# Moving the fill of the second attention's score pipeline into the projection ahead of it

**Profiler page.** One profiled execution on the slowest core, in us unless ns is written; L12 is line 12 of the kernel. 1 busy time (PEld: TensorE's weight loads), 2 busy tenths in 40 slices (PEclk: granted clock), 3 DMA queues, 4 the chain that ended last, 5 costly groups with the idle time before them and its releaser, 6 DMA issues. The chain is left out here.

```text
span 2009.8 us, 37042 instructions
## 1 busy us (share of the span) xinstructions
PE 1919.6 (96%) x10600; PEld 878.8 (44%) x10600; DVE 1602.7 (80%) x2356; ACT 1282.8 (64%) x2470; POOL 408.0 (20%) x781
## 2 busy tenths in 40 slices
PE   7989999999999999899999898999999999999997
PEld 4533333333333333377777553333333333333344
DVE  5388999999989998167777648989998999989834
ACT  2327777777777777733333232777777777777753
POOL 1100000000000000134443200000354064245413
PEclk9969999999999999989999895999999999999999
DMA  7631111221111121000000053121122111112002
GB/s 269 201 83 35 42 33 34 42 48 34 38 37 34 35 53 32 1 1 1 0 0 0 24 146 74 36 42 33 34 40 50 34 35 40 34 34 51 9 2 84
DMA packets 82938, 93.27 MB, mean 46 GB/s; under 512 B 38960, under 2 KB 51898, under 8 KB 82874
## 3 DMA queue, kind: packets, MB, share of 16 engines
q1 hardware_dynamic: 81920, 91.70, 19.4%
q10 hardware_dynamic: 960, 0.85, 0.1%
HBM read 60.49 MB, written 32.01 MB: 46 GB/s over the span
## 5 line engine op out<-in xcount | busy, mean ns | idle before, releaser
L879 ACT ACTIVATE scratch<-psum 128x512 f32<-128x512 f32 x2048 | 1068.9, 604 | 371.5 <-PE psum L801 370.5
L909 DVE TENSOR_REDUCE minus_max<-psum 128x1 f32<-128x1024 f32 x1024 | 1205.5, 1219 | 118.2 <-PE psum L757 115.1
L801 PE MATMUL psum<-q_stack,k_stack 50*128 50x512 f32 x2048 | 799.1, 465 | 1.3 <-DVE minus_max L909 0.4
L757 PE MATMUL psum<-k_stack,q_stack 48*128 48x512 f32 x2048 | 690.4, 451 | 28.1 <-DVE z_res L926 12.7
L757 PEld LDWEIGHTS psum<-k_stack,q_stack 48*128 48x128 f32 x2048 | 315.5, 191 | 556.5 <-DVE minus_max L909 478.0
L781 PE MATMUL psum<-scratch,v_group 128*32 128x512 f32 x4096 | 547.1, 606 | 6.8 <-ACT scratch L864 1.7
L801 PEld LDWEIGHTS psum<-q_stack,k_stack 50*128 50x128 f32 x2048 | 332.9, 185 | 163.9 <-ACT scratch L879 159.0
L724 POOL TENSOR_TENSOR max_parts<-turned,zeros 128x32 fp32r<-128x32 f32 x64 | 16.1, 252 | 873.7 <-DVE turned L915 873.7
L781 PEld LDWEIGHTS psum<-scratch,v_group 128*32 128x32 f32 x4096 | 82.4, 108 | 142.2 <-issue 73.9
L1324 DVE SCALAR_TENSOR_TENSOR scratch<-psum,v_res,scratch 128x256 f32<-128x256 f32 x256 | 108.9, 477 | 26.0 <-PE psum L1097 10.3
L1095 PE MATMUL psum<-k_stack,x_pieces 128*128 128x512 f32 x256 | 107.4, 419 | 1.8 <-DVE x_pieces L1332 1.8
(11 more groups left out here) (145 smaller groups left out, 1388.9 us busy)
## 6 DMA issues: line engine op xcount, KB each, us to landing
q_stack<-q_parts SPq DMA_DIRECT2D x384, 64.0 KB, 2.1
k_stack<-k_parts SPq DMA_DIRECT2D x192, 128.0 KB, 4.2
q_parts<-scratch SPq DMA_DIRECT2D x16, 1024.0 KB, 4.2
k_parts<-scratch SPq DMA_DIRECT2D x8, 1024.0 KB, 4.4
x_res<-in_x SPq DMA_DIRECT2D x8, 512.0 KB, 6.9
q_stack<-max_parts SPq DMA_DIRECT2D x256, 4.0 KB
out<-x_res SPq DMA_DIRECT2D x8, 512.0 KB, 2.9
expert_w_sb<-in_expert_w SPq DMA_DIRECT2D x2, 1024.0 KB
```

The source lines that it names most:

```text
L757: ins = pe.matmul(m.psum[:, S_BANK + 2 * slot + kh, :], m.q_stack[rows, half_r % 4, pair, t * P:(t + 1) * P], m.k_stack[rows, half_r // 2 ...
L801: pe.matmul(m.psum[:, bank, :], m.k_stack[rows, r // 2 % 2, h // 2, s * P:(s + 1) * P], m.q_stack[rows, r % 4, h // 2, :], start=True, sto ...
L879: act.activation(probs[s % P_SLOTS][:, h, :], m.psum[:, st_ring(r, i)[0], :], ACT.Exp, scale=SCALE).then_inc(exp_done, 1)
L909: dve.tensor_reduce(m.minus_max[:, par, unit:unit + 1], banks, AX.XY, ALU.max, negate=True).then_inc(item_done, 1)
```

**Starting point.**

| what | before |
|---|---|
| time, median of 3 (lowest to highest) | 2013.17 us (2012.33 to 2014.37) |
| the profiled execution: time, span | 2011.57 us, 2009.8 us |
| busy: PE, DVE, ACT, POOL | 1919.6, 1602.7, 1282.8, 408.0 us |
| granted TensorE clock, mean | 0.971 of full speed |
| second projection, first transpose to last V product | 1137.2 to 1206.3 us |
| fill of layer 1's attention, first unit to first transposed score | 1211.9 to 1242.4 us |

**Computes.**

```python
x = x + _layernorm(_L0_attn_ref(_layernorm(x), ...))
x = x + _layernorm(_L0_ffn_ref(_layernorm(x), ...))
x = x + _layernorm(_L1_attn_ref(_layernorm(x), Wq, Wk, Wv))
x = x + _layernorm(_L1_ffn_ref(_layernorm(x), ...))

def _L1_attn_ref(x, Wq, Wk, Wv):
    q = (x @ Wq.T).reshape(B, S, NH, DK).transpose(0, 2, 1, 3)
    k = x @ Wk.T
    v = x @ Wv.T
    dist = softmax(einsum('bhqd,bkd->bhqk', q, k) * scale, axis=-1)
    return einsum('bhqk,bkd->bhqd', dist, v).transpose(0, 2, 1, 3).reshape(B, S, DIM_V)
```

**Modification.** In layer 1 the 24 units of the fill are computed inside the projection, six in each of the chunks 4 to 7, at fixed places between its matmuls and VectorE operations. They use one score slot, banks 0 and 1, so that a unit's matmuls wait for the reduction before. To make room the transposes move to banks 2 and 3, Q to 4 and 5, and K and V have one bank each (6 and 7). The first loads of q_stack and k_stack move from the projection's end to its chunks 2, 3 and 5, and the first maxima are split and sent through DRAM in chunk 6. The layer-1 projection is unrolled instead of looped, statistics move behind the low parts on VectorE, and the attention of layer 1 starts at period 0. ScalarE now waits for the projection's last stores before it writes the exponentials over their source. Layer 0 keeps its order. `HG * QT` is 16, `PARTS` is 2.

```diff
@@ -285,6 +285,48 @@
 
 
 
+class Maxima:
+
+    UNITS = HG * QT
+    SIDE = UNITS // 2
+    LOADS = 16 * 2 * PARTS
+
+    def __init__(self, nc, ctx, m, layer, max_dram):
+        def sem(name):
+            return ctx.enter_context(nc.semaphore(f"{name}_{layer}"))
+
+        self.m, self.dram = m, max_dram
+        self.item_full, self.item_done = sem("item_full"), sem("item_done")
+        self.loaded = [sem(f"max_loaded{i}") for i in range(2)]
+        self.turned, self.high, self.split, self.stored = (
+            sem("max_turned"), sem("max_high"), sem("max_split"), sem("max_stored"))
+        self.words = ctx.enter_context(nc.sbuf_tensor(f"turned_{layer}", [P, 2, BLOCK], F32))
+        self.parts = ctx.enter_context(nc.sbuf_tensor(f"max_parts_{layer}", [P, 2, PARTS, BLOCK], F32R))
+
+    def split_parts(self, pool, par, count):
+
+        pool.wait_ge(self.turned, count)
+        new = self.words[:, par, :]
+        high, low = (self.parts[:, par, i, :] for i in range(PARTS))
+        pool.tensor_tensor(high, new, self.m.zeros[:, :], ALU.add).then_inc(self.high, 1)
+        pool.wait_ge(self.high, count)
+        pool.tensor_tensor(low, new, high.bitcast(F32), ALU.subtract).then_inc(self.split, 1)
+
+    def through_dram(self, sp, par, slot, count):
+
+        sp.wait_ge(self.split, count)
+        sp.dma_start(self.dram[par, :, :, :].rearrange("s k c -> k s c"),
+                     self.parts[:, par, :, :].bitcast(F32)).then_inc(self.stored, 16)
+        sp.wait_ge(self.stored, 16 * count)
+        for side in (1, 0):
+            for part in range(PARTS):
+                row = side * ROW_TILE + ROWS + part
+                dst = self.m.q_stack[row:row + 1, slot, :, :].bitcast(F32)
+                src = self.dram[par, part, :, :].rearrange("(b u) c -> u b c", u=BLOCK)
+                sp.dma_start(dst.rearrange("o h (t b c) -> o (h t) b c", t=QT, c=BLOCK),
+                             src[side * self.SIDE:(side + 1) * self.SIDE, :, :]).then_inc(self.loaded[par], 16)
+
+
 def dft_views(m):
 
 
@@ -293,14 +335,29 @@
     return [flat[:, i * W:(i + 1) * W].rearrange("p (c n) -> p c n", c=KC) for i in (10, 11, 12, 13, 14, 15, 13)]
 
 
-def projection(nc, m, ctx, layer, stacks, io, loads=None, ones_dram=None):
+def projection(nc, m, ctx, layer, stacks, maxima, io, loads=None, ones_dram=None):
 
     shared = layer == 1
     wq, wk, wv = (m.wq1, m.wk1, m.wv1) if shared else (m.wq0, m.wk0, m.wv0)
     KB = 1 if shared else KC
     KR = DH if shared else P
     VN = DH if shared else D
-    XT_BANK, Q_BANK, K_BANK, V_BANK = 0, 2, 4, 6
+    XT_BANK, Q_BANK, K_BANK, V_BANK = (2, 4, 6, 7) if shared else (0, 2, 4, 6)
+
+    FILL_FROM, FILL_PER = 4, 6
+
+    def fill_unit(i):
+
+        half, k = i // maxima.UNITS, i % maxima.UNITS
+        return half, maxima.SIDE * (k % 2) + k // 2
+
+    def loop(engine, body, first, chain=None, per_chunk=0):
+
+        if not shared:
+            chunk_loop(engine, body, first, chain=chain, per_chunk=per_chunk)
+            return
+        for c in range(first, CHUNKS):
+            body(0, c)
 
     def sem(name):
         return ctx.enter_context(nc.semaphore(f"{name}_{layer}"))
@@ -360,6 +417,20 @@
                     sp.dma_start(dst.rearrange("o s (c r) t -> r (o s c) t", r=P),
                                  parts[i][:, :, :, :].rearrange("p s c t -> p (s c) t").bitcast(F32)).then_inc(stored[i], 16)
 
+            if shared:
+                if c == 2:
+                    for i in range(2):
+                        sp.wait_ge(stored[i], 16 * 2)
+                    stacks.load_q(sp, 0, 0)
+                    stacks.load_k(sp, 0, 0)
+                if c == 3:
+                    stacks.load_q(sp, 0, 1)
+                if c == 5:
+                    stacks.load_q(sp, 0, 2)
+                    stacks.load_k(sp, 0, 1)
+                if c == CHUNKS - 2:
+                    maxima.through_dram(sp, 0, 0, 1)
+                return
             if isinstance(c, int) and c == CHUNKS - 3:
                 for i in range(2):
                     sp.wait_ge(stored[i], 16 * (CHUNKS - 2))
@@ -377,7 +448,7 @@
                 row = side * ROW_TILE + ROWS
                 sp.dma_start(m.k_stack[row:row + PARTS, :, :, :].bitcast(F32).rearrange("s g h t -> s (g h t)"),
                              ones_dram).then_inc(stacks.ones_loaded, 16)
-        chunk_loop(sp, body, 0)
+        loop(sp, body, 0)
         if loads:
             sp.wait_ge(loads.rest, loads.n_rest)
             sp.wait_ge(loads.ones_stored, 16)
@@ -394,7 +465,9 @@
         if part != "rest":
             body(0, part)
             return
-        chunk_loop(pool, body, EARLY - 2, chain=pool_chain, per_chunk=1)
+        loop(pool, body, EARLY - 2, chain=pool_chain, per_chunk=1)
+        if shared:
+            maxima.split_parts(pool, 0, 1)
         if loads:
             pool.memset(m.v_group[:, :, :, :, :], 0.0).then_inc(presets, 1)
 
@@ -402,7 +475,7 @@
             pool.memset(m.v_group[:, :, :, :, DH:DH + 1], 1.0).then_inc(presets, 1)
 
     def vector(dve, part="rest"):
-        def body(J, u):
+        def normal(J, u):
             c = 2 * J + u
             if on(J, u, 1):
                 nxt = (u + 1) % 2
@@ -416,6 +489,8 @@
 
                     dve.tensor_copy(m.mean[:, bass.ds((c + 1) * CHUNK, CHUNK)], mv[:, nxt, :, 0])
                     dve.tensor_copy(m.rstd[:, bass.ds((c + 1) * CHUNK, CHUNK)], rstd[:, nxt, :])
+        def statistics(J, u):
+            c = 2 * J + u
             if on(J, u, 2):
                 if loads and isinstance(J, int):
                     sem, n = (loads.x_first[c + 2], 16) if c + 2 < 2 else (loads.x_rest, 16 * (CHUNKS - 2))
@@ -428,18 +503,45 @@
                 for t in range(CHUNK):
                     ins = dve.bn_aggr(mv[:, u % 2, t, :], bn[:, t, :])
                 ins.then_inc(stats_ready, 1)
-            if not on(J, u):
-                return
-            for i in range(2):
+        def take_low(J, u, i):
+            c = 2 * J + u
+            if on(J, u):
                 r = slice(0, rows[i])
                 dve.wait_ge(high[i], c + 1)
                 dve.tensor_tensor(parts[i][r, 1, 0:blocks[i], :], in_psum(i),
                                   parts[i][r, 0, 0:blocks[i], :].bitcast(F32), ALU.subtract).then_inc(low[i], 1)
 
+        def reduce(c, *places):
+            if not shared or c < FILL_FROM:
+                return
+            for place in places:
+                index = FILL_PER * (c - FILL_FROM) + place
+                half, unit = fill_unit(index)
+                dve.wait_ge(maxima.item_full, index + 1)
+                dve.tensor_reduce(m.minus_max[:, half, unit:unit + 1], m.psum[:, 0:2, :], AX.XY, ALU.max,
+                                  negate=True).then_inc(maxima.item_done, 1)
+                if index == maxima.UNITS - 1:
+                    dve.wait_ge(maxima.item_done, index + 1)
+                    dve.transpose(maxima.words[:, 0, :], m.minus_max[:, 0, :]).then_inc(maxima.turned, 1)
+
+        def body(J, u):
+            c = 2 * J + u
+            normal(J, u)
+            if not shared:
+                statistics(J, u)
+            reduce(c, 0, 1)
+            take_low(J, u, 0)
+            reduce(c, 2)
+            take_low(J, u, 1)
+            reduce(c, 3)
+            if shared:
+                statistics(J, u)
+            reduce(c, 4, 5)
+
         if part != "rest":
             body(0, part)
             return
-        chunk_loop(dve, body, EARLY - 2, chain=dve_chain, per_chunk=1)
+        loop(dve, body, EARLY - 2, chain=dve_chain, per_chunk=1)
 
     def scalar(act):
         def take_high(i, c):
@@ -460,20 +562,38 @@
             if not on(J, u):
                 return
             act.wait_ge(v_full, c + 1)
+            if shared:
+                v_new = m.psum[:, V_BANK, 0:CHUNK * VN].rearrange("p (t n) -> p t n", n=VN)
+
+                dst = m.v[:, bass.ds(b * (GROUPS // B), 1), qh * CHUNK:(qh + 1) * CHUNK, 0:DH]
+                act.copy(dst.rearrange("p o t n -> p (o t) n"), v_new).then_inc(v_copied, 1)
+                return
             v_new = m.psum[:, V_BANK:V_BANK + 2, :].rearrange("p b (t n) -> p (b t) n", n=D)
-            if shared:
-
-                dst = m.v[:, bass.ds(b * (GROUPS // B), 1), qh * CHUNK:(qh + 1) * CHUNK, 0:DH]
-                act.copy(dst.rearrange("p o t n -> p (o t) n"), v_new[:, :, 0:DH]).then_inc(v_copied, 1)
-                return
             for hg in range(GROUPS // B):
                 dst = m.v[:, bass.ds(b * (GROUPS // B) + hg, 1), qh * CHUNK:(qh + 1) * CHUNK, :]
                 ins = act.copy(dst.rearrange("p o t n -> p (o t) n"), v_new[:, :, hg * GF:(hg + 1) * GF])
             ins.then_inc(v_copied, 1)
 
-        chunk_loop(act, body, -1)
+        loop(act, body, -1)
 
     def tensor(pe):
+        def fill(c, place):
+
+            if not shared or c < FILL_FROM:
+                return
+            index = FILL_PER * (c - FILL_FROM) + place
```

(84 more changed lines are left out.)

**Forecast.** VectorE was taken to bound the fill and, after the change, chunks 4 to 7: 30.4 us removed less 18 leaves 12, plus 2 to 3 from earlier loads, about 15 us; 1998.5 us, 8 times in 10 between 1993 and 2006.

**After the run.** Run time stayed within half a per cent, up by 0.27%.

| what | before | changed |
|---|---|---|
| time, median of 15 (lowest to highest) | 2012.33 us (2010.1 to 2018.79) | 2018.62 us (2015.09 to 2023.23) |
| the profiled execution: time, span | 2011.57, 2009.8 us | 2019.94, 2018.1 us |
| start of chunk 4's Q product to the first transposed score | 1174.69 to 1242.39: 67.70 us | 1175.86 to 1251.72: 75.86 us |
| first exponential to the end of the span | 766.6 us | 765.5 us |

The ratio is 1.0027, with a 95% interval of 1.0019 to 1.0036: the change made the kernel slower. The two profiled spans differ by 8.3 us. The third line of the table holds 8.2 of them; the start of the stretch moved by only 1.2 us, and behind the first exponential the changed kernel is 1.1 us shorter. So the question is one stretch of some 70 us.

A forecast was written before the change was run, and what follows sets the result against it.

The forecast's parts named there:

- TensorE has some 10.7 us of work in a chunk of 13.9 us and should mostly keep its full clock.: Chunks 4 to 7 of the projection: TensorE has 10.7 us of work per 13.9 us chunk, clock mostly full.
- the half clock in all four chunks: Rival, chunks 4 to 7: idle gaps halve the clock, four chunks over 66 us, about 2018 us; slower had chance 0.03.
- stores held behind loads: Part of the half-clock rival: stores held behind the loads, counted in its about 2018 us; no size of its own.
- the size of a chunk at full clock: Chunks 4 to 7: about 13.9 us each, chunk 6 12.1, chunk 7 10.7; 50.6 us in all, 18 us dearer.
- The fill behind the projection: Between projection and first exponential: 24 units of 1.27 us, bound by VectorE; the change removes 30.4 us.
- nothing behind the first exponential changed: After the first exponential: nothing later is bound by this stretch, so what the first exponential gains, the end gains.
- The moved loads: Projection's last chunk: earlier loads spread out the DMA traffic that held up its rounding, worth 2 to 3 us more.

The follow-up runs named there:

- the fitted kernel: The changed kernel plus one idle matmul before the waits at places 3 and 4 of chunks 4 to 6, two each in chunk 7: 2009.13 us, ratio 0.9986.

**Why the prediction was wrong.**

The prediction was 1998.5 us, 15 us faster; the kernel took 2018.62 us, 0.27% slower (interval 0.19 to 0.36%).

**The main cause of the loss** is TensorE's clock: holding it took 7.9 us off the changed kernel, more than the 6.3 us that it lost to the kernel before. The change moved the fill, the 24 score units that the attention needs before its first exponential, into the projection's chunks 4 to 7. There each unit (two matmuls, then VectorE's reduction) needs the only slot that the unit before it used. At two of the six units of a chunk TensorE has too little other work between and waits 0.73 us for the reduction (1.32 us in chunk 7). Around these waits the granted clock drops to half (1.2 of 2.4 GHz), for 37.9 of the 75.86 us from chunk 4's first product to the attention's first transposed score. Before, the same work took 67.70 us, and the half clock, about 33 us of it, fell on the fill and the gap ahead of it, where VectorE or nothing was the bound. With idle matmuls put into those waits, and nothing else changed but a wait for the copy of the V product that has long been met, the kernel took 2009.13 instead of 2017.03 us, run side by side; in the two traces the stretch took 62.87 instead of 74.43 us, at a mean clock of 0.97 instead of 0.78.

**The step that failed: "TensorE has some 10.7 us of work in a chunk of 13.9 us and should mostly keep its full clock."** Nothing in the rows bore that out. The projection's last chunks, at full clock, had TensorE without a gap (33.70 of 33.70 us), and the fill, in which it waited 0.18 us for VectorE before every second unit, ran at 0.50. That row was quoted, but only for a rival, the half clock in all four chunks, that got no more than the chance of 0.03 for slower. The rival was the right mechanism. That its time came too, about 2018 us, is partly luck: it took the clock for low throughout and added stores held behind loads, while the clock was low for half of the time and the next term was too small as well.

**The second miss is the size of a chunk at full clock,** and in microseconds it is as large as the first. A chunk was summed as VectorE's work and its waits, 13.9 us, then 12.1 without statistics and 10.7 without normalising: 50.6 us for the four. VectorE's own work was right in this sum, 43.8 us against 44.04 measured, but it doesn't set the length. TensorE's own work was taken too small: with the reductions cut to 32 columns a bank, a chunk at full clock kept it busy for 12.69 us, not 10.7. And with a single slot the order unit, reduction, unit is a chain through both engines, 2.05 us from one unit to the next where TensorE has only 0.66 us of transposes to put between. With the idle matmuls and the clock nearly held, chunk 5 took 14.62 us, chunk 6 15.89 (with part of its Q product at the half level) and chunk 7 16.27 (with 1.58 us for the change of block behind it). Leaving out the statistics took away only a wait of 0.30 us before a chunk's last unit, which the fitted kernel has in chunks 4 and 5 and not in 6 and 7.

Put together from the traces: the sum meant 52.7 us for the stretch (67.70 less 15). With the clock nearly held it was 62.87, which is 10 us more, and in the changed kernel's run beside it 74.43, another 11.6. The medians of the same two kernels give the clock less, 7.9 us, and leave the larger part of the miss to the size of the chunks: with the clock nearly held the kernel is 3.4 us faster than before and not 15.

**What was right.** The fill behind the projection did disappear, 30.48 us of it, and nothing behind the first exponential changed: 766.6 us before, 765.5 after. The moved loads helped as said, but less: with the fill put back and the rest of the change kept, the gap between the last V product and the first unit shrank from 5.63 to 3.67 us while the chunks grew by 1.1 us. That kernel took 2007.48 us beside 2013.91 for the kernel before, so all of the loss, and more, is the fill's place. The first unit also waited 0.71 us for its k_stack, 1.5 us with the idle matmuls.

**Whether the fill's new place pays at all with the clock held is open.** By its ratio to the kernel before (0.9986), the kernel with the fitted idle matmuls is 4.6 us slower than the one with the fill put back (0.9963, on another chip); in the traces its stretch is 4 us shorter (62.87 against 66.93 us), but there the fastest execution of the one stands beside the slowest of the other.

**The waits are not the whole reason for the clock.** With the reductions cut to 32 columns a bank, so that TensorE hardly waited, the half level still held for 11.4 of 57.02 us (mean clock 0.90), and the kernel took 2002.22 us. Which of the short matmuls adds to it is open.

The Trainium skill, "TensorE: Matmul & The Clock Gate", section "A second HAM failure mode: psum-queue depth-cycling", tells of a kernel that cycles through PSUM banks and lets TensorE idle briefly between groups of matmuls so often that its clock swings between the two levels. The changed kernel's trace agrees: the clock fell four times in chunks 4 to 7, each time at or near the V product that follows two waits of 0.73 us (1.32 in chunk 7). The run with the cut reductions shows that it can fall without such waits. The same page of the Trainium skill, section "Terms", gives the penalty as the throttled time times one half at the half level. Here 29 us less of half clock (32.7 against 3.8 us, side by side) gave back 11.6 us, 0.40 of it. Part of the difference is that TensorE waited anyway in some of that time: 1.58 us before the first transposed score, and 0.30 us before a unit in chunks 4 and 5 once the clock was held.

**What to carry to other kernels.**

Before moving units with a VectorE wait into a stretch that TensorE bounds, ask what the waits do to its clock: in their old place a half clock may be nearly free, in the new one the matmuls around them pay for it. With one slot, sum the chain unit, reduction, unit place by place, and don't take the busier engine's total. Where short waits can't be avoided, idle matmuls measured to fit them can hold the clock (0.78 to 0.97 here), while ones that overrun them cost their full length (2023.75 us with six more a chunk).

**What the runs showed of the hardware.**

- The executions of one kernel differ by their clock: of the changed kernel's 15 runs the three at a mean clock of 0.973 took 2015.09 to 2015.2 us, and the one at 0.968 took 2023.23 us. The time follows the clock in between, so a gain of 5 us needs many runs.
- A float32 matmul of 128x384 occupies TensorE for 0.64 us at full clock (three of them instead of two between the same units took 2.03 instead of 1.39 us) and stands in the trace as two records, as each 128x512 float32 matmul does (3.68 us for the four of a Q product, in eight records).
- The full clock was lost in all four chunks that held two waits of 0.73 us (1.32 us in the last), and nearly kept, 0.97, with the same waits filled. With the waits all but gone and the reductions cut it was lost too, but for less time, 0.90 over 57.02 us: a trace that shows TensorE busy does not by itself say that the clock is full.
- What the half level costs by kind of work, at half and at full clock: one block of the Q product 3.78 and 1.98 us, the V product 3.59 and 1.96, a unit's two matmuls 1.22 and 0.73.
